# Two graph poolings of a GNN kernel: half turns that join two sources' edge counts in one two-byte number

## The chip, the cores and the metric

One core of a Trainium2 chip. The metric is the device time of one execution in microseconds (us). Engines: TensorE (PE), VectorE (DVE), ScalarE (ACT), GpSimd (POOL), and SyncE (SP), which issues DMAs. SBUF is on-chip memory of 128 partitions, PSUM holds TensorE's results in 8 banks of 512 four-byte columns per partition.

## The reference, cut to what matters

3,125 nodes with 128 features, 100,000 edges. A two-layer network runs first, then a graph U-Net: graph convolutions over all nodes, three times a pooling that keeps the better half of the nodes, and the way back up. Of the U-Net:

```python
for i in range(DEPTH):                      # DEPTH = 3
    x = gcn_conv(x, dn_W[i], dn_b[i], src, dst, mask, n)
    x = jax.nn.relu(bn_train(x, dn_g[i], dn_beta[i]))
    xs.append(x)
    k = int(RATIO * n)                      # RATIO = 0.5
    x2, src2, dst2, mask2, idx = topk_pool(x, pool_w[i], src, dst, mask, k)
    stack.append((src, dst, mask, idx, n))
    x, src, dst, mask, n = (x2, src2, dst2, mask2, k)
```

`topk_pool` keeps the `k` nodes with the highest score and the edges of which both ends are kept. `gcn_conv` sums neighbours' rows over the edges. 3,125 nodes become 1,562, then 781, then 390.

## The kernel before, in words

**The matrix of edges.** The edges are kept as a matrix of counts, `adj`: how many edges go from each source to each destination. A count is stored as count x 0.125 (`COUNT`) in one byte, `float8e4`; no count is above 15. Summing neighbours is then a product on TensorE. Level 0 has 25 tiles of 128 nodes, level 1 13 tiles, level 2 seven.

**A pooling** of level 0 or 1 must cut rows and columns of this matrix down to the kept nodes. Rows are picked by an indirect DMA from a table in device memory; columns become rows by turning the matrix, which is a matmul of each 128 x 128 block with the identity `ident_h`. So a packing runs in these steps, in `pack` on TensorE and in counterparts on the other engines:

1. GpSimd gathers the kept source rows from `both_table` (L854), 13 gathers at level 0 and 7 at level 1, in groups (`store_groups`: 5, 4 and 4 tiles; 4 and 3). At level 0 it then moves the nodes' features and keys out of the gathered rows (L869, L870).
2. *Half turns* (L2980): for each source tile `m` and each destination tile `d` one matmul with a gathered block as weights and the identity as moving data. 25 x 13 = 325 at level 0, 13 x 7 = 91 at level 1. They fill a PSUM bank with up to four blocks; that is a *unit* (`half_units`). Units go alternately to ScalarE (even numbers, banks 0 to 2) and VectorE (odd, banks 3 to 5), which copy them to one byte a count (L2258 and L1726). Level 0 has 82 such units, level 1 26.
3. SyncE stores the turned rows to `half_table` (L742), two DMAs for each group, each as soon as the units of its destination tiles are copied. At level 0 the table is 3,200 rows of 1,664 bytes, at level 1 1,664 rows of 896. Two buffers (`half_at`) serve the groups in turn, so at level 0 the copies of group 2 wait for the stores of group 0.
4. TensorE then does part of the skip connections' sums (`skip_sums`, L2887), 50 matmuls at level 0.
5. When all stores have landed, GpSimd gathers the kept destination rows from `half_table` (L854), 13 and 7 gathers; TensorE waits for them in pairs.
6. *Full turns* (L2989): 13 x 13 and 7 x 7 blocks with the identity again. For each target tile there are the units of four blocks that `gather_groups` gives: at level 0 four, with 512, 512, 512 and 128 columns, at level 1 two, with 512 and 384. Their numbers run on from the half turns, so the parity of the half units decides which engine takes which. `sum_degrees` (L2954) follows two tiles behind, with matmuls of one column.
7. Degrees' roots on VectorE, filling matmuls `spin` (L3009), and the sums of the next convolution (L3163).

**What sets the order.** Each engine has its own written program; semaphores join them. `act_turned` and `dve_turned` count copied units, `half_stored` counts landed stores, `src_gathered` and `rows_gathered` landed gathers, `rows_moved` GpSimd's moves. TensorE writes units strictly in turn and waits for a bank until its third unit back on that engine was copied. `region12` holds the gathered rows, `region34` the turned ones. `ident16` is the two-byte identity that the building of `adj` uses at the start, and nothing later.

## Time and profile before

| | us |
|---|---|
| median of three timed runs | 1006.67 |
| their range | 1004.84 to 1006.76 |
| the profiled execution, its own time | 1003.48 |
| its span in the profile | 1001.6 |
| PE busy in the span | 888.8 (89%) |
| DVE busy | 577.5 (58%) |
| ACT busy | 356.6 (36%) |
| POOL busy | 66.6 (7%) |

The times in the rows below are those of the profiled execution, in us from the start of its span. Busy shares are over the whole span; what a stage is worth is read in that stage. Level 0's packing lies between about 622 and 695 us, level 1's between about 743 and 791.

### The profile page before, as it was taken

Reading aid. Unit: us, or ns where it says so; the run is one execution under the profiler, and the core shown is the slowest. Engines: PE = TensorE matmul, PEld = TensorE weight load, DVE = VectorE, ACT = ScalarE, POOL = GpSimd, SP = SyncE. Lnnn points to the kernel's source line nnn. Section 1 sums busy time; section 2 is a strip of 40 time slices with the busy share of each in tenths; the row PEclk is TensorE's granted clock in tenths of the full one; section 3 lists DMA queues with packets and bytes.
Section 4 is the critical chain, followed back from the end, with each engine's and each line's share of the span. In section 5 each row is a group of like instructions: output and inputs, shape, how many; then the busy total and the mean of one; then the engine's idle time right before and its main releaser. Section 6 shows DMA issues by size and latency. Waiting matters only on the chain.

```text
span 1001.6 us, 16956 instructions
## 1 busy us (share of the span) xinstructions
PE 888.8 (89%) x6863; PEld 582.2 (58%) x6863; DVE 577.5 (58%) x1528; ACT 356.6 (36%) x1041; POOL 66.6 (7%) x89
## 2 busy tenths in 40 slices
PE   2247999998999999999999999998986878899997
PEld 1246666866755557775575575667544545456555
DVE  5889999987928934463231158457352654526211
ACT  0777777742661001464011041456204412112100
POOL 4100000000000000000000000513012100220000
PEclk9979999999999999999999999999999798999999
DMA  5010000009910002003000002786025100241002
GB/s 157 14 30 2 2 2 1 2 2 358 403 60 1 1 1 66 1 2 130 1 1 1 1 2 68 257 232 198 1 54 164 40 1 2 77 186 70 1 1 67
DMA packets 39438, 66.48 MB, mean 66 GB/s; under 512 B 3525, under 2 KB 27310, under 8 KB 38838
## 3 DMA queue, kind: packets, MB, share of 16 engines
q1 hardware_dynamic: 34464, 45.94, 13.3%
q0 software_dynamic: 4000, 17.73, 5.4%
q10 hardware_dynamic: 886, 1.61, 0.5%
q8 instruction: 58, 0.95, 0.4%
q14 instruction: 30, 0.25, 0.1%
HBM read 28.96 MB, written 36.32 MB: 65 GB/s over the span
## 4 chain that ended last, share of the span: by engine, by line
PE 61%; DVE 25%; ACT 5%; DMA 3%; issue 2%; POOL 1%; ACTq 0%; DVEq 0%; SPq 0%; POOLq 0%
PE psum L3163 26%; PE psum L2658 7%; PE psum L2546 7%; DVE region L1098 6%; DVE region L1124 5%; PE psum L2887 4%; DVE region L1726 2%; PE psum L2623 2%; PE psum L2445 2%; PE psum L3009 2%; DVE region L1110 2%; POOL region L854 1%; PE psum L3111 1%; DMA nodebuf<-in_x 1%; PE psum L2471 1%
## 5 line engine op out<-in xcount | busy, mean ns | idle before, releaser
L3163 PE MATMUL psum<-adj,region 128*128 128x448 fp8e4 (+1 forms) x1200 | 202.6, 329 | 1.1 <-DVE region L1965 1.0
L3163 PEld LDWEIGHTS psum<-adj,region 128*128 128x128 f16 x1200 | 116.5, 98 | 81.0 <-DVE region L1965 1.7
L2105 ACT ACTIVATE adj<-psum 128x400 fp8e4<-128x400 f32 x196 | 98.0, 504 | 40.0 <-PE psum L2480 29.7
L2471 PE MATMUL psum<-region 128*128 128x150 bf16 x784 | 86.3, 235 | 27.3 <-DVE region L1124 17.0
L2471 PEld LDWEIGHTS psum<-region 128*128 128x128 bf16 x784 | 60.8, 101 | 60.6 <-DVE region L1124 30.1
L2445 PE MATMUL psum<-adj,region 128*128 128x448 fp8e4 x350 | 90.4, 350 | 0.0
L1993 DVE SCALAR_TENSOR_TENSOR region<-psum,unfit,region 128x448 f32<-128x448 f32 (+3 forms) x34 | 20.1, 622 | 110.5 <-PE psum L3163 98.4
L3163 PE MATMUL psum<-region 128*128 128x448 fp8e4 (+3 forms) x452 | 77.1, 330 | 3.4 <-DVE region L1965 3.4
L1726 DVE CAST region<-psum 128x512 fp8e4<-128x512 f32 (+2 forms) x87 | 46.6, 598 | 55.7 <-PE psum L2989 28.3
L1098 DVE TENSOR_TENSOR region<-iota_lo,region 128x2560 bf16<-128x2560 bf16 x49 | 73.8, 1506 | 4.9 <-PE psum L2480 4.8
L2258 ACT ACTIVATE region<-psum 128x512 fp8e4<-128x512 f32 (+6 forms) x109 | 58.7, 593 | 47.6 <-PE psum L3050 17.6
L2887 PE MATMUL psum<-adj,nodebuf 128*128 128x448 fp8e4 x350 | 70.6, 353 | 0.0
L2658 PE MATMUL psum<-adj,region 128*128 128x448 fp8e4 x350 | 69.3, 355 | 0.0
L1124 DVE TENSOR_TENSOR region<-iota_key,region 128x2400 bf16<-128x2400 bf16 x48 | 68.3, 1424 | 0.0
L2546 PE MATMUL psum<-adj,region 128*128 128x448 fp8e4 x350 | 67.8, 353 | 0.1
L3163 PEld LDWEIGHTS psum<-region 128*128 128x128 f16 x452 | 43.9, 98 | 35.9 <-DVE region L1965 3.9
L854 POOL DMA_INDIRECT region<-both_table,node_of x20 | 18.9, 945 | 666.4 <-DVE node_of L1902 660.9
L1965 DVE SCALAR_TENSOR_TENSOR region<-psum,dcol,region 128x128 f16<-128x128 f32 x82 | 22.8, 345 | 63.9 <-ACT region L2258 63.9
L2351 ACT ACTIVATE region<-region,bn 128x512 f32<-128x512 f32 (+7 forms) x16 | 14.2, 948 | 124.3 <-DVE bn L2034 124.3
L2258 ACT ACTIVATE region<-psum,dcol 128x128 f16<-128x128 f32 x82 | 23.1, 377 | 86.3 <-PE psum L3111 81.6
L2546 PEld LDWEIGHTS psum<-adj,region 128*128 128x128 f16 x350 | 34.2, 98 | 30.4
L2658 PEld LDWEIGHTS psum<-adj,region 128*128 128x128 f16 x350 | 34.4, 99 | 29.9 <-issue 0.4
(390 smaller groups left out, 1343.6 us busy)
## 6 DMA issues: line engine op xcount, KB each, us to landing
both_table<-adj SPq DMA_DIRECT2D x1, 10000.0 KB, 28.8
adj_table<-adj SPq DMA_DIRECT2D x1, 10000.0 KB, 54.8
region<-dk_dram SPq DMA_DIRECT2D x2, 1568.0 KB, 7.4
both_table<-region SPq DMA_DIRECT2D x1, 2704.0 KB, 9.6
half_table<-region SPq DMA_DIRECT2D x2, 832.0 KB, 5.2
xs_dram<-nodebuf SPq DMA_DIRECT2D x1, 1600.0 KB, 5.2
nodebuf<-xs_dram SPq DMA_DIRECT2D x1, 1600.0 KB, 6.3
half_table<-region SPq DMA_DIRECT2D x2, 768.0 KB, 5.6
```

Of the source, the lines that this page charges most:

```text
L854: pool.indirect_dma_start(out=to, out_offset=None, in_=table, in_offset=bass.IndirectOffsetOnAxis(ap=rows, axis=0)).then_inc(signal, DMA)
L1098: nc.vector.tensor_tensor(hot_lo[:, r], iota_lo[:].rearrange("p (o n) i -> p o n i", o=1).broadcast_to((P, HOT_COLS // 2, P, 2)), lo_of.br ...
L1124: nc.vector.tensor_tensor(hot_key[:, r, 0:2, :, 0:n, :].rearrange("p c j n i -> p (c j) n i"), iota_key[:, MIDDLE:MIDDLE + n, :].rearrange ...
L1726: v.tensor_copy(to, source, saturate=False).then_inc(dve_turned, 1)
L2105: nc.scalar.activation(adj_dests[:, :, 2 * WIN * q:2 * WIN * (q + 1)], psum[:, q % BUILD_BANKS, 0:2 * KEYS].rearrange("p (j t) -> p t j", ...
L2258: copy = lambda to, source, **k: nc.scalar.activation(to, source, ACT.Copy, **k)
L2445: last = pe.matmul(psum[:, 6 + b % 2, 0:BLOCK], parts0[:, t, k, :], adj[:, t * PAD + b * BLOCK:t * PAD + (b + 1) * BLOCK], start=(n == 0), ...
L2471: pe.matmul(bank[:, i * KEYS + k0:i * KEYS + k1], hot_lo[:, r, c * BATCH_PAIRS + j, :, i], hot_key[:, r, c, j, k0 - keys_at(b == BATCHES - ...
L2546: last = pe.matmul(psum[:, b, 0:BLOCK], weight(t, k), adj[:, t * PAD + b * BLOCK:t * PAD + (b + 1) * BLOCK], start=(t == 0 and k == 0), st ...
L2658: last = pe.matmul(psum[:, b, 0:BLOCK], parts1[:, t, k, P:2 * P], adj[:, t * PAD + b * BLOCK:t * PAD + (b + 1) * BLOCK], start=(t == 0 and ...
L2887: last = pe.matmul(psum[:, bank + b, 0:width], skip_parts[level][:, t, k, :], rows, start=(t == 0 and k == 0), stop=(t == LEVEL_TILES[leve ...
L3163: last = pe.matmul(psum[:, b if b < BLOCKS else LAST_BANK, 0:width], here[:, t, k, :], rows, start=(t == 0 and k == 0), stop=(t == n_src - ...
```

## The change

A half turn no longer multiplies with the identity (128 x 128) but with a matrix `join` of 128 x 64: column `i` has 1 / 0.125 in row `2i` and 256 / 0.125 in row `2i + 1`. One result is therefore count of source `2i` + 256 x count of source `2i + 1`, a whole number that is stored in two bytes (`U16`). Its two bytes are the two counts, as whole numbers in a byte each, in the order in which they lay before: the half table keeps its size and layout. Read as `float8e4`, a byte with the whole number n below 16 is n / 512, so the full turns multiply by 512 x 0.125 (`CODE * COUNT`) when they are copied and give count x 0.125 as before.

- A unit of half turns still has up to 512 columns, which are now eight blocks: two destination tiles of four source tiles, or eight of one.
- `join` lies in the bytes of `ident16`, written by two VectorE instructions at level 0's `pick`.
- Group 2 of level 0 is turned into `region12`, over source rows of group 0, and waits for the first two `rows_moved` instead of `half_stored`.
- GpSimd moves features and keys group by group (six instructions for two).

```diff
-        units += [(g, d, 1, 0, min(n, 4)) for d in range(LEVEL_TILES[level])]
+        units += [(g, d, min(2, tiles - d), 0, min(n, 4)) for d in range(0, tiles, 2)]
         if n > 4:
-            units += [(g, d, count, 4, n - 4) for d, count in fours(LEVEL_TILES[level])]
+            units += [(g, d, min(8, tiles - d), 4, n - 4) for d in range(0, tiles, 8)]
...
+        join = ident16[:, 0:P // 2].bitcast(F16)
+        ROWS_MOVED = 2 * len(store_groups(0))
...
+            if level == 0 and g == 2:
+                return region12[:, 0:LEVEL_TILES[0] * words].rearrange("p (d w) -> p d w", w=words)
...
-                to = half_rows(level, g).bitcast(FP8)[:, d0:d0 + count, at * P:(at + n) * P]
-                return e, k, bank, to, psum[:, bank, 0:count * n * P].rearrange("p (d n) -> p d n", d=count)
+                to = half_rows(level, g).bitcast(U16)[:, d0:d0 + count, at * P // 2:(at + n) * P // 2]
+                return e, k, bank, to, psum[:, bank, 0:count * n * P // 2].rearrange("p (d n) -> p d n", d=count)
...
-                        for g in range(len(store_groups(0))):
+                        for g, (m0, n) in enumerate(store_groups(0)):
                             pool.wait_ge(src_gathered[g], src_arrived(0, g))
-                        pool.tensor_copy(packed_rows[1][:, :, 0:P], gathered_rows[0][:, :, 0:P]).then_inc(rows_moved, 1)
-                        pool.tensor_copy(packed_keys, gathered_rows[0][:, :, P:P + 4]).then_inc(rows_moved, 1)
-                        pool.wait_ge(rows_moved, 2)
+                            pool.tensor_copy(packed_rows[1][:, m0:m0 + n, 0:P], gathered_rows[0][:, m0:m0 + n, 0:P]).then_inc(rows_moved, 1)
+                            pool.tensor_copy(packed_keys[:, m0:m0 + n, :], gathered_rows[0][:, m0:m0 + n, P:P + 4]).then_inc(rows_moved, 1)
+                        pool.wait_ge(rows_moved, ROWS_MOVED)
...
-                            g = half_units(level)[u][0]
-                            dve.wait_ge(half_stored[g % 2], half_saved(level, g - 2))
+                            dve.wait_ge(rows_moved, 2)
                         dve.wait_ge(dve_turn_done, k + 1)
-                        v.tensor_copy(to, source, saturate=False).then_inc(dve_turned, 1)
+                        if u < len(half_units(level)):
+                            v.tensor_copy(to, source).then_inc(dve_turned, 1)
+                        else:
+                            v.tensor_scalar(to, source, CODE * COUNT, None, ALU.mult, saturate=False).then_inc(dve_turned, 1)
...
+                        step(v.tensor_scalar(join, ident_h[:].rearrange("p (n i) -> p n i", i=2)[:, :, 0], 1.0 / COUNT, None, ALU.mult))
+                        mark(v.scalar_tensor_tensor(join, ident_h[:].rearrange("p (n i) -> p n i", i=2)[:, :, 1], 256.0 / COUNT, join, ALU.mult, ALU.add))
...
-                            copy(to, source, saturate=False).then_inc(act_turned, 1)
+                            if u < len(half_units(below)):
+                                copy(to, source).then_inc(act_turned, 1)
+                            else:
+                                copy(to, source, scale=CODE * COUNT, saturate=False).then_inc(act_turned, 1)
...
-                                at = ((d - d0) * n + m - m0) * P
-                                last = pe.matmul(psum[:, bank, at:at + P], src_block(below, m).bitcast(FP8)[:, d * P:(d + 1) * P], ident_h[:],
+                                at = ((d - d0) * n + m - m0) * P // 2
+                                last = pe.matmul(psum[:, bank, at:at + P // 2], src_block(below, m).bitcast(FP8)[:, d * P:(d + 1) * P], join,
```

VectorE's order in the packing of level 0 before, from the picked node numbers through the half turns into the full turns; a row gives line, operation, tiles, shape and how many in a row:

```order
L1902 TENSOR_SCALAR node_of<-psum 128x13
L1726 CAST region34<-psum 128x512 x12
L1726 CAST region34<-psum 128x4x128 x3
L1726 CAST region34<-psum 128x128
L1726 CAST region34<-psum 128x512 x25
L1726 CAST region12<-psum 128x4x128
L1726 CAST region12<-psum 128x128
```

And now the same place:

```order
L1912 TENSOR_SCALAR node_of<-psum 128x13
L1732 CAST region34<-psum 128x2x256 x6
L1732 CAST region34<-psum 128x8x64 x2
L1732 CAST region34<-psum 128x512 x6
L1732 CAST region34<-psum 128x256
L1732 CAST region12<-psum 128x512 x6
L1734 TENSOR_SCALAR region12<-psum 128x4x128 x26
```

41 half-turn copies became 21, the last six of which go to `region12`. In the full turns VectorE had large and small units in alternation (512 and 128 columns, one of each for every tile); now it has all 26 of one size, 512, because the number of half units is odd, and ScalarE has one of 512 and one of 128.

TensorE's order at the same place before, from the skip sums ahead of the half turns to the first full turns:

```order
L2887 MATMUL psum<-adj,nodebuf 128x448 x64
L2980 MATMUL psum<-ident_h,region12 128x128 x325
L2887 MATMUL psum<-adj,nodebuf 128x448 x50
L2989 MATMUL psum<-ident_h,region12 128x128 x26
L2954 MATMUL psum<-ones_col,region12 128x1 x12
```

And now:

```order
L2899 MATMUL psum<-adj,nodebuf 128x448 x64
L2992 MATMUL psum<-ident16,region12 128x64 x325
L2899 MATMUL psum<-adj,nodebuf 128x448 x50
L3001 MATMUL psum<-ident_h,region12 128x128 x26
L2966 MATMUL psum<-ones_col,region12 128x1 x12
```

The 325 half turns keep their number and place and have half the columns (`ident16` is where `join` lies); nothing moved past them.

## Rows read from the trace of the kernel before

**Rows 1.** The page, busy time by engine.
```profile
PE 888.8 (89%) x6863; PEld 582.2 (58%) x6863; DVE 577.5 (58%) x1528; ACT 356.6 (36%) x1041; POOL 66.6 (7%) x89
```

**Rows 2.** Chain that ended last, level 0: start us, us, what.
```profile
658.27 7.27 DVE region L1726 x12
665.60 4.32 DMA half_table<-region
...
670.69 0.97 POOL region L854
...
684.44 3.73 DMA region<-half_table,node_of
...
688.21 0.90 PE psum L2989 x13
...
690.97 0.90 DVE region L1726 x2
```

**Rows 3.** The same chain at level 1.
```profile
761.00 6.94 DVE region L1726 x13
...
768.01 4.06 DMA half_table<-region
...
785.82 5.18 PE psum L3009 x14
```

**Rows 4.** Timeline, level 0's half turns: start, us, engine, line, operation, [idle before].
```profile
639.68 1.68 ACT L2258 ACTIVATE region<-psum,unfit 128x448 f32<-128x448 f32 x3 [17.67 <-PE psum L2887]
...
640.37 17.77 PE L2980 MATMUL psum<-ident_h,region 128*128 128x128 f16 x249 [0.72 <-ACT region L2258]
...
641.03 16.43 DVE L1726 CAST region<-psum 128x512 fp8e4<-128x512 f32 x28 [13.29 <-PE psum L2980]
...
644.58 12.40 ACT L2258 ACTIVATE region<-psum 128x512 fp8e4<-128x512 f32 x22
...
648.79 1.57 POOL L869 COPY region<-region 128x1664 f32<-128x1664 f32 x1 [4.35 <-DMA region<-both_table,node_of]
...
649.57 16.39 SPq L742 DMA_DIRECT2D half_table<-region  x6
...
657.66 6.85 ACT L2258 ACTIVATE region<-psum 128x512 fp8e4<-128x512 f32 x12 [0.68 <-DMA half_table<-region]
...
664.02 9.62 PE L2887 MATMUL psum<-adj,nodebuf 128*128 128x448 fp8e4 x50
```

**Rows 5.** Sums by stretch: busy us (count) by engine, PEclk, DMA share, GB/s.
```profile
644.00:648.00 4.00, 4.00 (x57) 3.02 (x56) 4.00 (x8) 4.00 (x9) 0.44 (x1) 1.00 0.89 358
648.00:650.40 2.40, 2.29 (x33) 1.67 (x31) 2.40 (x6) 2.29 (x5) 1.61 (x2) 1.00 0.03 7
650.40:661.00 10.60, 10.33 (x147) 8.02 (x145) 10.40 (x18) 9.91 (x19) 0.17 (x1) 1.00 1.14 326
661.00:667.00 6.00, 6.00 (x60) 3.85 (x58) 4.53 (x8) 3.50 (x6) 0.00 (x0) 1.00 0.71 199
```

**Rows 6.** Timeline of TensorE, level 0's first full turns and degree sums.
```profile
675.25 1.62 PE L2989 MATMUL psum<-ident_h,region 128*128 128x128 f16 x26 [1.61 <-DMA region<-half_table,node_of]
...
677.04 0.44 PE L2954 MATMUL psum<-ones_col,region 128*128 128x1 f16 x12 [0.16 <-issue]
```

**Rows 7.** Sums by stretch, level 1's full turns and the dense sums behind.
```profile
776.90:785.60 8.70, 7.22 (x96) 6.62 (x96) 3.90 (x7) 4.18 (x7) 3.43 (x4) 0.50 0.27 66
785.60:790.90 5.30, 5.30 (x22) 2.21 (x21) 4.25 (x18) 3.49 (x12) 0.94 (x1) 0.51 0.28 77
```

**Rows 8.** Timeline of TensorE, level 1's full turns.
```profile
776.92 1.65 PE L2989 MATMUL psum<-ident_h,region 128*128 128x128 f16 x14 [6.25 <-DMA region<-half_table,node_of]
...
779.27 0.93 PE L2989 MATMUL psum<-ident_h,region 128*128 128x128 f16 x7 [0.25 <-DMA region<-half_table,node_of]
779.99 0.35 PE L2954 MATMUL psum<-ones_col,region 128*128 128x1 f16 x6
...
780.23 0.91 PE L2989 MATMUL psum<-ident_h,region 128*128 128x128 f16 x7
```

More of the change, by code:

```diff
@@ L30 @@
 U32 = mybir.dt.uint32
+U16 = mybir.dt.uint16
 P = 128
@@ L112 @@
 BOTH_ROW = (932, 550)
+CODE = 512.0
 assert all(BOTH_ROW[lv] >= ROW[lv] // 4 + NODE_ROW[lv] for lv in range(2))
@@ L136, in half_units @@
 def half_units(level):
-    units = []
+    units, tiles = [], LEVEL_TILES[level]
     for g, (m0, n) in enumerate(store_groups(level)):
-        units += [(g, d, 1, 0, min(n, 4)) for d in range(LEVEL_TILES[level])]
+        units += [(g, d, min(2, tiles - d), 0, min(n, 4)) for d in range(0, tiles, 2)]
         if n > 4:
-            units += [(g, d, count, 4, n - 4) for d, count in fours(LEVEL_TILES[level])]
+            units += [(g, d, min(8, tiles - d), 4, n - 4) for d in range(0, tiles, 8)]
     return units
@@ L2307, in _ @@
                             if u < len(half_units(below)) and half_units(below)[u][0] >= 2:
-                                g = half_units(below)[u][0]
-                                act.wait_ge(half_stored[g % 2], half_saved(below, g - 2))
+                                act.wait_ge(rows_moved, 2)
                             act.wait_ge(act_turn_done, k + 1)
-                            copy(to, source, saturate=False).then_inc(act_turned, 1)
+                            if u < len(half_units(below)):
+                                copy(to, source).then_inc(act_turned, 1)
+                            else:
+                                copy(to, source, scale=CODE * COUNT, saturate=False).then_inc(act_turned, 1)
                         if below < PACKINGS:
                             if level == 1:
-                                act.wait_ge(rows_moved, 2)
+                                act.wait_ge(rows_moved, ROWS_MOVED)
                             else:
```

## The prediction

> **What bounds the kernel now.** I read the page's first lines, then the chain that ended last in the two packing stages, then the timeline and the sums by stretch there. TensorE is busy 89% of the span [rows 1], but the change touches none of its long sums. It touches two places where the chain leaves TensorE. At level 0 [rows 2] the chain goes through VectorE's copies of half turns (until 665.54), the last store of the half table (4.32 us, landed 669.92), the first gather of stored rows at 670.69, eleven gathers further to 684.44 (13.75 / 11 = 1.25 us each, GpSimd's issue), a landing of 3.73 us, and the last full turns to 691.87. At level 1 [rows 3] it is the same in small: copies from 761.00, the store landed 772.07, and after gathers and full turns the sums of L3009 from 785.82.
>
> In the half turns of level 0 two engines copy out alternate units. VectorE makes 28 copies in 16.43 us, and each lasts 0.68 by itself, so one begins every (16.43 - 0.68) / 27 = 0.58 us [rows 4]; at level 1 13 of them take 6.94 [rows 3], and I count 0.60 for each of 512 columns and 0.47 for each of 384. ScalarE keeps step, since TensorE writes the units in turn. TensorE could go faster: 26 identity matmuls of the full turns begin within 1.62 - 0.22 = 1.40 us, one every 56 ns [rows 6]. 325 of them would be 18.2 us; the stage takes 24.5. So the copies set the pace, with a wait of 0.68 us before 657.66 for the first stores to free a buffer [rows 4].
>
> The DMA queues are the next limit. The source gathers keep them at 358 GB/s until about 648, then they stand at 7 GB/s until the first store moves at 650.4, run full at 326 GB/s to 661, and have holes after it (199 GB/s) since the last group is copied late [rows 5].
>
> **The change, part by part.**
>
> *Half the copies.* A unit still has 512 columns but holds eight blocks instead of four. Level 0 goes from 82 units to 43 (17, 13, 13 by group), level 1 from 26 to 14. No row shows a copy to two-byte integers. The nearest are ScalarE's to one byte (22 in 12.40 us, 0.56 each) and to four bytes (3 in 1.68, 0.56 each) [rows 4], so output width costs nothing visible on either side of two bytes; I take 0.60 us a pair of units, VectorE's pace. The other bound is double, which would leave the stage as it is.
>
> *Matmuls of 64 columns.* Between 56 ns (128 columns) and 25 ns (1 column: 12 in 0.44 us, the last 0.16 [rows 6]). A pair of units has 16: 0.40 to 0.90 us. Half way it is 0.65, and 64 columns being half of 128 puts it nearer 0.5. I take the copies' 0.60. At 56 ns the stage would last 18.2 us, still ahead of what the DMA queues need (below).
>
> The Trainium skill ("TensorE: Matmul & The Clock Gate", Back-to-back issue gap) speaks against the change here: in a stream of weight load and matmul pairs both ops set the spacing, some 81 ns at 128 columns. Halving the columns would then save little, and 325 x 81 ns = 26 us would leave level 0 with no gain. The trace does not bear that out: 56 ns with a weight load before each, 25 ns for one column.
>
> *When things then happen at level 0.* TensorE starts at 640.37 as now. The first store needs unit 15, VectorE's seventh: 641.03 + 6 x 0.60 + 0.68 = 645.3 instead of 649.57. Groups 0 and 1 are out by about 650; group 2's rows have landed by 648.79 (GpSimd's copy starts then [rows 4]), some tenths later with stores beside them; the last copy ends at 641.03 + 20 x 0.60 + 0.68 = 653.7, say 654 to 655. So from 645.3 on the queues always have work. The half table of level 0 is 3,200 rows x 1,664 bytes = 5.32 MB; at 326 GB/s that is 16.3 us. Counting the gathers' last bytes to 648.2 and everything behind them without a hole: 664.5, landed 664.8, against 669.92. That is 5.1 us. The last store alone would allow 654.5 + 4.3 = 658.8, so the queues decide, not the copies: of some 11 us taken off the copies only 5.1 reach the chain. Bounds: the two holes filled only in part, 3.5; a slightly better rate with more stores queued, 5.8.
>
> *The third group's place.* It goes into region12, over source rows already turned, and waits for GpSimd's move of group 0's rows instead of for the first stores. GpSimd's move of all thirteen blocks takes 1.57 us [rows 4]; five of them 0.6. Its last gather is out 4.35 us before that move, at 644.4 [rows 4], so group 0 is moved by 645.5, some five microseconds before it is asked for. Six moves instead of two cost GpSimd nothing that shows: it then waits for the stores until 664.8. The 0.7 us wait at 657.6 is in the 5.1.
>
> *The full turns.* They get a multiplication in the same pass; I price it at nothing (same elements, same engines). But 43 is odd, so VectorE now takes the two large groups that ScalarE took: 26 copies of 512, 1.20 us for each target tile, against 1.25 between gathers. It keeps up until the end, where three tiles stand at once: now TensorE needs 1.05 us for each (13 x 56 ns and 13 x 25 ns [rows 6]; the last three take from 688.21 to 691.87 [rows 2]), then VectorE 1.20. Cost 0.4 us (0.15 to 0.6).
>
> *The joining matrix.* Two small VectorE operations before the scores of level 0, where VectorE waits for TensorE's first products: nothing; without that cover 0.3 us.
>
> *Level 1.* VectorE's 13 copies become 3 of 512, 3 of 384 and a short one: the end moves from 767.94 to about 764.7. Bytes are 1,664 x 896 = 1.49 MB, 4.6 us, from 762.6 at the earliest; the last store alone takes 4.06. Landed about 769.0 instead of 772.07: 3.0 us (2.0 if the matmuls stay at 56 ns, 3.4 at best). Nothing flips here: 14 is even.
>
> *The clock.* TensorE now goes from the half turns straight into 50 sums of L2887 (to 673.64) and waits only 1.61 us for the first stored rows [rows 4, 6]. After the change it ends them at about 664 and the rows come at 670.1, so it waits 6 to 7 us. At level 1 such a wait stands in the trace: TensorE idle 6.25 us before 776.92 [rows 8], the granted clock 0.50 (1.2 GHz) through the full turns to 785.6 and on to 790.9, inside the dense sums of L3009 [rows 7]. I expect the fall at level 0. Level 0 has 13 matmuls a tile, not 7, so TensorE is asked for more per gather; its first two tiles have 26 back to back. If the clock is back at 1.00 within the first three or four tiles, the backlog is made up before the last gathers land, for some 0.1 us.
>
> Sum: -5.1 + 0.4 + 0.1 - 3.0 = -7.6, and I keep 0.4 for what the clock may cost beyond that: -7.2. From the profiled execution's 1003.48 us that gives 996.3; it lies 3.2 us under the median 1006.67, so the predicted median is 999.5.
>
> **The rivals.**
>
> *The clock stays at 0.50 through level 0's full turns, and it is slower.* At level 1 at 0.50 seven matmuls begin over 0.72 us (103 ns each) and the seven one-column ones over 0.24 (34 ns) [rows 8]. A level 0 tile would take 13 x 103 + 13 x 34 ns = 1.78 us, more than the 1.25 between gathers: TensorE becomes the bound, 2 x 1.34 + 11 x 1.78 = 22.3 us from 670.1, then the last copies: about 693.7 instead of 691.87. Then the dense sums at half speed: at level 1 5.18 us for 14 where full speed would need about half [rows 3], 2.4 us more. Level 0 is 4.2 us worse than now, level 1 gives 3.0 back: +1.2, 1007.9, up to 1009.5 if the low stretch runs on. The point from which it decides lies behind the full turns: low up to the last tile is still -1.2, low 2.4 us of sums further is +1.2. For it: the low stretch of level 1, through work much like this. Against: the busier TensorE. The same page of the Trainium skill (HAM oscillation) says that idle gaps bring the half rate back and sustained work releases it; level 1's rows agree with the first half, and it makes this rival likelier, not dearer. Chance 0.22: 0.12 of it within 0.2%, 0.07 slower by more, 0.03 faster (low for a part only).
>
> *The queues don't take the stores earlier.* The stores mix with the source gathers from 645.3, delay group 2's rows, and run at the 199 GB/s that [rows 5] has later. Then level 0 gives 2 us or less and level 1 its 3: -4.5, 1002.2. For it: small rows of 512 bytes. Against: 326 GB/s over 10.6 us with the same rows. Chance 0.15, all faster.
>
> *The copies don't get shorter.* Two-byte output, or the 64-column matmul with its weight load, costs double. Both stages stay as they are and the flip costs 0.4: 1006.7 to 1007. Only the widths above speak against it. Chance 0.05, 0.01 of it slower by over 0.2%.
>
> The forecast has 0.58.
>
> **How the numbers follow.** 0.2% is about 2 us, what a measurement of this kernel can tell from no change. Forecast 996.8 to 1002 by the bounds (5.8 or 3.5 at level 0, 3.4 or 2.0 at level 1). The range needs a fifth left out: from 996.8, which drops the best corner, to 1007.0, which takes in the queue case and half of the clock case. Faster 0.58 + 0.15 + 0.03 = 0.76; same 0.12 + 0.04 = 0.16; slower 0.07 + 0.01 = 0.08.
>
> **What would show it.** Right: the first L742 store at about 645.3 and the last landing at 664 to 666; DMA over 300 GB/s without a hole between; the last half-turn copy at 653 to 655; TensorE idle 6 us before the full turns; level 1's landing 3 us after its own last copy moved by 3. Wrong: copies of over 0.8 us, matmuls of half turns 56 ns apart or more, a hole in the DMA after 648, or clock 0.50 until past the last tile of level 0, which would put the end near or above the old time.

## The result, and the profile after

The changed kernel takes 1000.62 us in the median of 14 runs (994.5 to 1003.4); the kernel before, on the same chip and in turn with it, 1004.56 (14 runs). The ratio is 0.9956, 95% interval [0.9935, 0.9976]: 4.4 us faster (the two medians by themselves differ by 3.9). The prediction said 999.5 and faster, by 7.2 us. The median hits better than the gain does, since the kernel before ran 2.1 us under the three runs that the prediction started from.

The profiled execution took 994.5 us (span 992.6, mean clock 0.979), 9.0 us under that of before, and it is the fastest of the 14. Five stretches add up to the difference, each read from the same event in both traces: 0.5 us ahead of the half turns, 3.1 in level 0's packing, 0.5 between the levels, 1.7 in level 1's packing, and 3.1 at the third pooling, near 821 to 832 us, which has no half turns in it. There the granted clock is all that differs: the trace of before has a stretch at half speed and the one of after has none.

The kernel before, sums by stretch (busy us (count) of PE, PEld, DVE, ACT, POOL, then PEclk, DMA share, GB/s):
```profile
824.80:832.00 7.20, 6.71 (x48) 3.21 (x46) 4.27 (x17) 2.15 (x7) 0.00 (x0) 0.53 0.01 2
```
After, the same place:
```profile
820.50:827.50 7.00, 6.78 (x35) 3.51 (x33) 3.72 (x10) 2.92 (x8) 0.00 (x0) 1.00 0.00 0
```
This stretch comes and goes among kernels that are alike there. From level 1's last copy of full turns to the end it takes 215.2 to 217.5 us in the eight traces that have a stretch at half clock here, and 213.1 to 213.2 in the six that have none. So the profiles' 9.0 us overstates the change; 3.1 + 1.7 = 4.8 us is its own part, and the 4.4 of the ratio agrees.

Level 0, timeline of after (to be set against [rows 4]; start, us, engine, line, operation, [idle before]):
```profile
639.82 4.25 PE L2992 MATMUL psum<-ident,region 128*128 128x64 f16 x125 [0.73 <-ACT region L2268]
...
640.50 8.80 DVE L1732 CAST region<-psum 128x512 uint16<-128x512 f32 x15 [13.32 <-PE psum L2992]
640.70 3.92 ACT L2268 ACTIVATE region<-psum 128x512 uint16<-128x512 f32 x9
...
644.86 14.62 SPq L748 DMA_DIRECT2D half_table<-region  x6
...
649.02 3.20 PE L2992 MATMUL psum<-ident,region 128*128 128x64 f16 x100 [0.45 <-DMA region<-both_table,node_of]
...
649.75 3.68 DVE L1732 CAST region<-psum 128x512 uint16<-128x512 f32 x6 [0.46 <-POOL keys L876]
...
652.06 3.38 PE L2899 MATMUL psum<-adj,nodebuf 128*128 128x448 fp8e4 x17
655.79 6.40 PE L2899 MATMUL psum<-adj,nodebuf 128*128 128x448 fp8e4 x33 [0.35 <-issue]
...
666.39 0.97 POOL L860 DMA_INDIRECT region<-half_table,node_of  x1 [16.68 <-DMA half_table<-region]
...
670.92 2.93 PE L3001 MATMUL psum<-ident_h,region 128*128 128x128 f16 x26 [8.73 <-DMA region<-half_table,node_of]
```
15 copies take 8.80 us, 0.58 apart as before: output of two bytes costs nothing. The 64-column matmuls begin (4.25 - 0.2) / 124 = 33 ns apart. Copies end at 653.43 (predicted 653.7), 13.6 us after the first matmul, where they took 25.2. The first store issues at 644.86 (predicted 645.3). All of that is 11.6 us off the copies. The landing, against the first matmul, comes only 3.75 us earlier: 665.62 - 639.82 = 25.80, before 669.92 - 640.37 = 29.55. SyncE's six issues last 14.62 us. In the kernel before each takes 0.36 to 0.38 us of the engine; here, one by one, 0.36, 1.92, 4.08, 2.55, 2.71 and 2.40. The profile names nothing that they wait for. That the queue has no room for them is an inference: the first one is always short, and in e4_oldwait and e5_double (below), where the last group comes late, the last two take 0.36 again.

The chain that ended last, after, level 0 (start us, us, what; to be set against [rows 2]):
```profile
642.92 5.96 DMA region<-both_table,node_of
...
652.84 1.35 SPq L748
...
654.28 2.71 SPq L748
...
657.08 8.54 DMA half_table<-region
...
666.39 0.97 POOL region L860
...
677.67 3.95 DMA region<-half_table,node_of
...
682.11 6.08 DVE region L1734 x10
```
VectorE's twelve copies of half turns, 7.27 us of the chain, are gone from it. In their place stand the last source gather (landed 648.88), seven copies of ScalarE (649.51 to 652.84) and two issues of SyncE, and the last store has grown from 4.32 us to 8.54: it is issued early and lies in the queue behind others. At the end VectorE is behind, with ten copies of full turns in a row.

Sums by stretch, after (to be set against [rows 5, 7]):
```profile
648.00:650.40 2.40, 1.66 (x52) 1.56 (x52) 1.94 (x5) 1.40 (x3) 0.77 (x2) 1.00 1.12 342
650.40:663.40 13.00, 11.44 (x109) 6.37 (x104) 3.04 (x6) 3.06 (x7) 0.00 (x0) 1.00 1.17 316
663.40:665.30 1.90, 0.00 (x0) 0.00 (x0) 0.00 (x0) 0.00 (x0) 0.00 (x0) 1.00 0.48 126
667.50:670.90 3.40, 0.00 (x0) 0.01 (x1) 0.00 (x0) 0.00 (x0) 2.63 (x3) 0.50 0.59 149
670.90:674.30 3.40, 3.38 (x43) 3.40 (x44) 2.50 (x4) 1.62 (x4) 2.49 (x4) 0.52 0.55 164
674.30:688.20 13.90, 12.82 (x286) 11.62 (x282) 13.52 (x23) 8.42 (x22) 6.24 (x7) 1.00 0.46 125
757.60:766.20 8.60, 5.12 (x77) 4.51 (x73) 2.76 (x6) 5.69 (x11) 0.00 (x0) 1.00 0.79 239
```
The hole before 650.4 is filled, 342 GB/s for 7. From there on the queues move 316 GB/s, not the 326 of [rows 5], and in the last 1.9 us 126. The granted clock falls in TensorE's 8.73 us of idling and is back 3.4 us into the full turns.

Level 1, the same chain (to be set against [rows 3]):
```profile
756.81 3.56 DVE region L1732 x7
760.43 5.81 DMA half_table<-region
...
779.93 4.44 PE psum L3021 x14
```
Seven copies take 3.56 us where thirteen took 6.94. The last store takes 5.81 where it took 4.06, so half of what the copies gave goes there.

### The profile page after: what moved, and what is told of

Read it like the earlier page. It is cut to its first block, busy times and chain, and to the rows that moved or that the text cites. A ratio compares the mean times of both kernels' runs of the same rounds, so it can differ in the third digit from the quotient of the medians.

```text
span 992.6 us, 16847 instructions
## 1 busy us (share of the span) xinstructions
PE 872.1 (88%) x6863; PEld 572.1 (58%) x6863; DVE 567.3 (57%) x1504; ACT 337.8 (34%) x1016; POOL 67.2 (7%) x93
## 4 chain that ended last, share of the span: by engine, by line
PE 59%; DVE 25%; ACT 6%; DMA 5%; issue 3%; POOL 2%; SPq 0%; ACTq 0%; DVEq 0%; POOLq 0%
PE psum L3175 27%; PE psum L2670 7%; PE psum L2558 7%; DVE region L1104 6%; DVE region L1130 5%; PE psum L2899 3%; POOL region L860 2%; PE psum L2635 2%; PE psum L2457 2%; DVE region L1116 2%; DMA half_table<-region 1%; PE psum L3123 1%; PE psum L3021 1%; ACT region L2268 1%; DMA nodebuf<-in_x 1%
## 5 line engine op out<-in xcount | busy, mean ns | idle before, releaser
L2483 PE MATMUL psum<-region 128*128 128x150 bf16 x784 | 86.2, 235 | 27.4 <-DVE region L1130 17.0
L2268 ACT ACTIVATE region<-psum 128x128 fp8e4<-128x128 f32 (+8 forms) x84 | 40.1, 536 | 57.3 <-PE psum L3001 25.6
L2899 PEld LDWEIGHTS psum<-adj,nodebuf 128*128 128x128 f16 x350 | 33.7, 101 | 28.4 <-issue 1.3
## 6 DMA issues: line engine op xcount, KB each, us to landing
both_table<-region SPq DMA_DIRECT2D x1, 2704.0 KB, 10.8
```

Of the source, the lines that this page charges most:

```text
L2268: copy = lambda to, source, **k: nc.scalar.activation(to, source, ACT.Copy, **k)
L2483: pe.matmul(bank[:, i * KEYS + k0:i * KEYS + k1], hot_lo[:, r, c * BATCH_PAIRS + j, :, i], hot_key[:, r, c, j, k0 - keys_at(b == BATCHES - ...
L2899: last = pe.matmul(psum[:, bank + b, 0:width], skip_parts[level][:, t, k, :], rows, start=(t == 0 and k == 0), stop=(t == LEVEL_TILES[leve ...
```

## The experiments

Twelve runs in three sets of four, each set on one chip with the kernel before in turn among them (its medians 1005.54, 1005.12 and 1005.16 us). The changed kernel was run again in two sets, and one experiment twice. Times in us from the traces count from the first half-turn matmul of the level. "Landed" is GpSimd's first gather of stored rows.

| kernel | ratio [95%] | median (runs) | level 0 copies end | landed | first dense sum after | level 1 landed |
|---|---|---|---|---|---|---|
| before | 1 | 1004.56 (14) | 25.2 | 30.3 | 54.7 | 12.5 |
| changed | 0.9956 [0.9935, 0.9976] | 1000.62 (14) | 13.6 | 26.6 | 51.5 | 10.8 |
| e0_again | 0.9943 [0.9921, 0.9964] | 999.3 (8) | 16.2 | 27.4 | 52.8 | 10.9 |
| e11_control | 0.9947 [0.9926, 0.9969] | 1000.44 (7) | 14.4 | 27.3 | 53.3 | 10.8 |
| e1_fill | 0.9969 [0.995, 0.9987] | 1002.2 (12) | 14.1 | 26.8 | 51.2 | 11.0 |
| e2_even | 0.9909 [0.9887, 0.993] | 995.09 (5) | 16.5 | 27.8 | 51.8 | 10.9 |
| e9_even_again | 0.9961 [0.994, 0.9981] | 1000.95 (10) | 14.5 | 27.3 | 51.2 | 10.9 |
| e7_even_fill | 0.9937 [0.9912, 0.9962] | 999.34 (6) | 14.0 | 28.1 | 52.7 | 11.1 |
| e3_level0 | 0.9956 [0.9938, 0.9973] | 999.97 (12) | 14.1 | 27.3 | 52.8 | 12.4 |
| e4_oldwait | 0.9915 [0.9893, 0.9936] | 996.59 (5) | 20.3 | 27.6 | 53.3 | 10.8 |
| e5_double | 1.0009 [0.9988, 1.0031] | 1005.17 (12) | 25.5 | 30.5 | 55.0 | 10.3 |
| e8_held | 1.0015 [0.9998, 1.0032] | 1006.2 (12) | 15.7 | 34.6 | 59.9 | 10.9 |
| e6_wide | 0.9906 [0.9883, 0.9929] | 996.1 (6) | 13.8 | 24.1 | 48.1 | 9.7 |
| e10_wide_later | 0.9921 [0.9889, 0.9952] | 997.09 (6) | 14.5 | 24.9 | 48.8 | 9.7 |

Read it with one caution. e2_even and e9_even_again are the same kernel, and their ratios lie 0.005 apart with intervals that don't meet. A difference of that size between two rows can't be put down to an edit by the ratios alone; the interval of one set is too narrow. Much of it goes with the clock. In the 29 executions of the changed kernel on record the time falls by 5.3 us for each 0.01 of mean granted clock (correlation -0.84), in 64 of the kernel before by 5.2 us (-0.76). e2_even's five have a mean clock of 0.974 and e9_even_again's ten 0.966 to 0.967, which by that line is 3.9 of the 5.9 us between their medians.

**The changed kernel again (e0_again, e11_control).**

> The changed kernel itself once more, on the chip of the three below, so that they can be read against it. Both theories: 0.9956 within 0.002; its traces show the same stages as the first one's, 26.6 us from the first half turn to the first gather of stored rows at level 0 and 10.8 at level 1, with another pattern of half clock.

> The changed kernel again, as the partner of the three above on their chip: ratio 0.9945 within 0.002, mean clock 0.970.

0.9943 and 0.9947 beside 0.9956: the result stands. The traces differ more than the times do. In e0_again TensorE waits 2.21 us in the middle of the half turns, for nothing that the profile names, and behind the gap the clock falls. The stop comes at the same instruction, ahead of the 222nd half turn, in all three traces of the changed kernel: 0.42, 2.21 and 1.20 us.

Timeline of TensorE, e0_again:
```profile
640.09 4.25 PE L2992 MATMUL psum<-ident,region 128*128 128x64 f16 x125 [0.73 <-ACT region L2268]
644.50 3.63 PE L2992 MATMUL psum<-ident,region 128*128 128x64 f16 x96 [0.16 <-DVE region L1732]
650.34 4.75 PE L2992 MATMUL psum<-ident,region 128*128 128x64 f16 x104 [2.21 <-issue]
654.93 9.62 PE L2899 MATMUL psum<-adj,nodebuf 128*128 128x448 fp8e4 x50
```
Sums by stretch, e0_again:
```profile
647.90:650.30 2.40, 0.23 (x8) 0.20 (x5) 1.33 (x3) 0.86 (x2) 0.66 (x2) 1.00 1.07 341
651.00:654.40 3.40, 3.40 (x72) 3.40 (x70) 2.61 (x5) 2.39 (x5) 0.00 (x0) 0.54 1.14 329
```
The copies end 2.6 us later for it and the stores land 0.9 later: the queues had work all the while.

**TensorE kept busy in its wait (e1_fill).** Products that nobody reads (the identity with 448 columns of `adj`), 38 at level 0 and 34 at level 1, in the wait for the stored rows.
```
 skip_sums(1..)
+pe.wait_ge(skip_out, SKIP_OUT[1]); spin(38)
 ...
 skip_rows
+pe.wait_ge(skip_kept, SKIP_GROUPS[1]); spin(34)
```


> The changed kernel, with matmuls that nobody reads in TensorE's wait before the full turns: 38 of 448 columns at level 0 and 34 at level 1 (7.2 and 6.4 us at full clock). Nothing is left out. Theory: the wait of 8.7 us lets the granted clock fall to 0.50, and in most executions it stays there for most of level 0's full turns; the profiled one, with 6.8 us at 0.50, was a lucky one. Then the ratio to the kernel before falls from 0.9956 to about 0.990, the mean clock is 0.985 or more in every execution, and L3021 of level 1 takes 2.7 instead of 4.4 us. Rival: the stretch of half clock costs nothing since the gathers set the pace, and the spread between executions is the DMA's: ratio 0.994 to 0.997, spread as before.

Sums by stretch, e1_fill, the wait and the first full turns of level 0:
```profile
660.00:674.00 14.00, 13.20 (x70) 6.66 (x69) 0.00 (x0) 0.63 (x1) 2.69 (x3) 1.00 0.81 211
```
At level 0 the clock does what was wanted: 1.00 through the full turns, and a mean of 0.978 for 0.969 over the runs. The time doesn't follow: 0.9969, and the expectation missed (0.990, mean 0.985 or more). Level 0's full turns and their copies take 16.7 us from the first one's start with the clock kept up, and 17.0 to 17.9 in the five traces with the same copies in which it falls. So the fill gives 0.3 to 1.2 us there: the gathers, 1.25 us apart, let TensorE make up most of 3 to 6 us at half clock before the last one. Level 1 takes some of it back. The clock falls there all the same, 3 us into the full turns, the 14 sums behind them are no shorter (4.84 us; after 4.58), and from the first half turn to the last full turn it takes 23.3 us (24.0 in e7_even_fill) where the changed kernel takes 22.7. Why it does stays open.

Timeline of TensorE, e1_fill, behind level 1's full turns:
```profile
784.04 4.84 PE L3027 MATMUL psum<-adj,ident_h 128*128 128x448 fp8e4 x14
```
After, the same place:
```profile
779.79 4.58 PE L3021 MATMUL psum<-adj,ident_h 128*128 128x448 fp8e4 x14
```

**The flip undone (e2_even, e9_even_again, e7_even_fill).** The last unit that holds two destination tiles is cut in two, so that level 0 has 44 and VectorE keeps the small groups of the full turns. e7_even_fill adds the products of e1_fill.
```
+if len(units) % 2:
+    g, d, count, at, n = units[-2]
+    units[-2:-1] = [(g, d, 1, at, n), (g, d + 1, 1, at, n)]
```


> The changed kernel with one unit of two destination tiles at level 0 cut into two, so that there are 44 half units and ScalarE has the large groups of the full turns again. Theory (the prediction's 0.4 us): the last full-turn copy at level 0 comes 0.4 us earlier after the last gather's landing, with a few tenths more if backlog stands behind VectorE; ratio 0.995. Rival: ScalarE's or TensorE's own pace sets the end and nothing moves: L3001 to L2966's last at the same distance, within 0.1 us.

> The kernel of e2_even once more beside the changed kernel, since its ratio of 0.9909 was better than its trace explains. Theory that the flip costs what its stages show, 0.1 us at full clock and 0.6 to 1.3 at half: 1 us under the changed kernel of the same call. Rival: the flip also keeps the clock low longer in many executions (mean clock 0.974 against 0.969 without and with it): 3 to 4 us under, mean clock 0.004 higher again.

> Both e1_fill and e2_even: ScalarE has the large groups again, and TensorE's waits are filled. Theory: from the first full turn to the last copy of level 0 it takes 16.4 us or less, and the mean clock is 0.975 or more; against the changed kernel on this chip -1 us for the packings, and what the fill gives behind them. Rival: the filling matmuls, which run beside the last stores, cost what they give; ratio as the changed kernel's.

e2_even alone would have read as 3 to 4 us; its repeat took that back. e9_even_again lies 0.5 us above e11_control with a mean clock of 0.966 to 0.967 for 0.970, so neither of its two forecasts came. In the traces the full turns and their copies take 16.4 and 16.2 us here, and 17.3, 17.7 and 17.0 in the three traces of the changed kernel, all five with a fall of the clock. Where the clock is up through the full turns it is 16.6 and 16.9 without the flip (before, e7_even_fill) and 16.7, 16.8 and 16.9 with it (e1_fill, e4_oldwait, e5_double). So the flip costs nothing visible by itself and about 1 us when TensorE is slow, and no ratio here can tell 1 us. e7_even_fill's forecast of 16.4 us or less missed; its mean clock, 0.9795, and its ratio, close to e0_again's on the same chip, fit its rival.

**Level 1 left as it was (e3_level0).** Joined units for level 0 alone; level 1 keeps the old units, copies and 128 columns.
```
+JOINED = (0,)
 ...
+    if level not in JOINED:
+        for g, (m0, n) in enumerate(store_groups(level)):
+            units += [(g, d, 1, 0, min(n, 4)) for d in range(tiles)]
 ...
+        return units
 ...
+width = P // 2 if below in JOINED else P
```

> The changed kernel with level 1 as it was before: identity, one byte a count, 26 half units, no scale; level 0 keeps the joined counts. Theory: level 0 gives about 3 us and level 1 about 1.6, so level 1's last store lands 1.6 us later after its first half turn than in the changed kernel (11.7 us against 10.1), and the ratio is about 0.997. Rival: level 1's stage is set by its DMAs alone, and level 1's packing takes as long as in the changed kernel.

Level 1's rows land 12.4 us after its first half turn, as before, for 10.8: that is what its half of the change gives, 1.6 us. The ratio, 0.9956 where 0.997 was expected, doesn't show 1.6 us.

**The third group's place (e4_oldwait).** Group 2 has the new place but waits for group 0's stores, as it did in the old one.
```
+dve.wait_ge(half_stored[g % 2], half_saved(level, g - 2))
 ...
+act.wait_ge(half_stored[g % 2], half_saved(below, g - 2))
```


> The changed kernel in which the copies of level 0's group 2 wait for group 0's stores as well, as they did before, though the buffer is free. Theory that the DMA queues set level 0: the copies end some microseconds later, but the last store lands within 0.5 us of the changed kernel's 665.6, so the third group's new place gave nothing; ratio 0.9956. Rival: the early copies of group 2 are what fills the queues, and the landing moves 2 to 4 us later: ratio 0.998 to 1.000.

Timeline of VectorE, e4_oldwait:
```profile
653.46 0.42 DVE L1734 CAST region<-psum 128x256 uint16<-128x256 f32 x1 [0.20 <-PE psum L2996]
660.07 2.51 DVE L1734 CAST region<-psum 128x512 uint16<-128x512 f32 x4 [6.18 <-DMA half_table<-region]
```
The last copies stand 6.18 us and end at 20.3 us for 13.6. The rows land at 27.6, inside the 26.6 to 28.1 of the kernels without the wait. The new place buys nothing that reaches the chain. The ratio, 0.9915, is under all three of the changed kernel, which nothing in this trace explains; its mean clock, 0.975 for 0.969 to 0.970, goes the same way as in e2_even.

**Every half turn of level 0 twice (e5_double).** 650 matmuls for 325.
```
+for again in range(2 if below == 0 else 1):
     last = pe.matmul(psum[:, bank, at:at + P // 2], ..., join, start=True, stop=True)
```

> The changed kernel with every half turn of level 0 written twice (the second writes the same result again): 650 matmuls of 64 columns for 325. Theory that the DMA queues set level 0: the half turns take some 19 us instead of 13.6, and the first gather of stored rows still comes 26.6 to 27.8 us after the first half turn; ratio as the changed kernel's within 0.002. Rival that TensorE or the copies set it: it moves 4 to 5 us later, ratio about 1.000.

Timeline of TensorE, e5_double:
```profile
639.93 6.85 PE L2993 MATMUL psum<-ident,region 128*128 128x64 f16 x229 [0.73 <-ACT region L2268]
647.75 3.78 PE L2993 MATMUL psum<-ident,region 128*128 128x64 f16 x123 [0.97 <-issue]
651.84 3.78 PE L2993 MATMUL psum<-ident,region 128*128 128x64 f16 x124 [0.30 <-issue]
658.36 3.78 PE L2993 MATMUL psum<-ident,region 128*128 128x64 f16 x124 [2.75 <-issue]
663.25 1.62 PE L2993 MATMUL psum<-ident,region 128*128 128x64 f16 x50 [1.11 <-issue]
```
(6.85 - 0.2) / 228 = 29 ns a matmul, and then a stop about every 124 of them, up to 2.75 us, with no tile to wait for. Each stop ends 1.3 to 1.5 us behind the end of a packet of the instruction queue (1.6 in after and e0_again); in the page of after that queue has 58 packets, 0.95 MB, 16 KB each. So one such packet seems to hold the code of some 124 pairs of weight load and matmul. The whole gain is gone: 1.0009, as the rival had it, though level 1's rows land no later than in the changed kernel. The expected landing, 26.6 to 27.8, missed, because the first store came 3.7 us later and not only the last copies: rows land 21.8 us after the first store, and 21.1 us in before and 21.5, 22.4 and 22.3 in the three traces of the changed kernel.

**Stores held back (e8_held).** SyncE sends level 0's first store when all copies are done.
```
+if lv == 0:
+    sp.wait_ge(act_turned, (len(units) + 1) // 2)
+    sp.wait_ge(dve_turned, len(units) // 2)
```


> The changed kernel, but SyncE sends level 0's first store only when the last half turn of level 0 is copied. Theory that TensorE's code loads stand behind the stores: without stores beside them the 325 half turns have no wait for issue over 0.7 us outside the wait for sources, and the last copy ends 13.0 to 13.7 us after the first half turn (13.6 to 16.5 in five traces with stores beside them); the stores then take 16 to 17 us by themselves, and the first gather of stored rows comes 30.5 to 31.5 us after the first half turn, ratio about 1.000. Rival: the waits for issue have nothing to do with the stores and come as before (one of 1 to 2.4 us).

Timeline of TensorE, e8_held:
```profile
649.57 0.28 PE L2995 MATMUL psum<-ident,region 128*128 128x64 f16 x4 [1.50 <-DVE region L1735]
650.07 4.62 PE L2995 MATMUL psum<-ident,region 128*128 128x64 f16 x100 [0.22 <-DMA region<-both_table,node_of]
```
Sums by stretch, e8_held:
```profile
651.00:654.30 3.30, 3.30 (x70) 3.30 (x68) 2.57 (x4) 2.49 (x5) 0.00 (x0) 0.53 0.03 5
656.90:673.60 16.70, 7.25 (x39) 3.52 (x36) 0.00 (x0) 0.63 (x1) 0.00 (x0) 0.83 1.13 316
```
With no gather beside them the stores move in 16.64 us (5.32 MB, 320 GB/s), the bound that the prediction took. In the changed kernel the same stores take 18.35 from their first packet to their last (19.1 in its two other traces). The expectation that TensorE would then have no stop missed: it stands 1.50 us ahead of the same 222nd half turn, right behind the source gathers (350 GB/s until 647, 15 GB/s while it stands), and the clock falls behind it with the queues almost empty. The instruction packet started at 647.16, still among the gathers. So it is not the stores alone that keep it waiting, if waiting is what it does. Landing missed too (34.6 for 30.5 to 31.5): the first store went out only at 15.8 us.

**Wider store groups (e6_wide, e10_wide_later).** Two groups for level 0's three and one for level 1's two, so that the pieces have 896 and 768 bytes for 640 and 512. In both, level 0 has 46 half units, an even number, so the flip is undone as well. e10_wide_later also holds the load of dk_dram until level 1's stores have landed.
```
-{13: [(0, 5), (5, 4), (9, 4)], 7: [(0, 4), (4, 3)]}
+{13: [(0, 7), (7, 6)], 7: [(0, 7)]}
 ...
+wide = 8 // (n - 4)
+for d in range(0, tiles, wide):
+    units += [(g, c, min(2, tiles - c), 0, 4) for c in range(d, min(d + wide, tiles), 2)]
+    units.append((g, d, min(wide, tiles - d), 4, n - 4))
```


> The changed kernel with fewer and wider pieces in the half table: level 0 in two groups of 7 and 6 source tiles (pieces of 896 and 768 bytes, 6,400 instead of 9,600), level 1 in one of 7 (896 bytes, 1,664 instead of 3,328). The same bytes. Theory A, the queues' time goes by pieces, about 600 per us: level 0's stores take some 11 us instead of 17, and the first gather of stored rows comes some 23 us after the first half turn instead of 26.6, with TensorE and the gathers of sources next in line; level 1's comes 1 to 2 us earlier; ratio about 0.990. Theory B, it goes by bytes at 320 GB/s: the first store starts 3 us later, since its group is larger, and the landing comes 1 to 3 us later; ratio 0.998.

> e6_wide, and the load of a row of level 1 (781 KB from dk_dram) waits until level 1's last store has landed instead of running beside it. Theory that it shares the queues with the last store: level 1's first gather of stored rows comes 9.0 us or less after its first half turn (9.7 in e6_wide), and nothing behind waits for the load. Rival: it starts behind the store's pieces in the queues and takes nothing from them: 9.7. Ratio 0.989 to 0.991 either way.

Sums by stretch, e6_wide, from the first store to the last:
```profile
651.30:662.00 10.70, 9.29 (x199) 7.09 (x194) 7.64 (x15) 6.72 (x15) 1.00 (x2) 1.00 1.08 351
662.00:668.40 6.40, 6.33 (x34) 3.25 (x34) 0.00 (x0) 0.00 (x0) 0.00 (x0) 1.00 0.83 262
```
17.2 and 17.8 us of stores for 18.35 to 19.1, rows landed 1.7 to 3.3 us earlier against TensorE's start at level 0 and 1.1 at level 1. TensorE starts 1.2 to 1.6 us later, since seven gathers must be there and not five; from the first gather's issue to the stored rows it is 37.6 and 38.0 us, and 38.5 to 39.3 in the changed kernel. Two thirds of the pieces (6,400 for 9,600) would take 12.2 us if pieces alone set the pace; bytes do, for the most part. At level 0 it is not even shown that the width helps: source gathers move beside the stores for 0.8 and 1.4 us here and for 1.8 to 2.3 in the changed kernel, and e8_held's narrow pieces, with no gather beside them, took 16.6 us. At level 1 one group for two, all pieces 896 bytes wide, brings the stores from 7.1 us to 6.2. The load held back changes nothing (9.7 both). Against the chain of before, 1.9 us at level 0 and 1.2 at level 1 (e6_wide, its later start taken off) beyond the change's 4.8 make 7.9 us, 0.992, so the traces fit the ratios; 1.0 of the 1.9 is in the full turns and their copies (16.3 us for 17.3), where the flip is undone. By its traces it is the best version found. The ratios alone can't say so, since e2_even and e4_oldwait had 0.9909 and 0.9915.

## Why the prediction was right, and where its sizes were off

*Half the copies, 64 columns: right.* 0.58 us a unit, uint16 at the price of one byte, matmuls 29 to 33 ns apart within bounds of 25 and 56. The rivals "the copies don't get shorter" and the rule of the Trainium skill ("TensorE: Matmul & The Clock Gate", Back-to-back issue gap) are both out here: 125 pairs of weight load and matmul ran 33 ns apart. At level 0, though, a pair seems to cost more than its own time. Faster matmuls use up their code faster, and the stops of e5_double would be the price when it isn't there.

*Stores ahead, -5.1 us: the right mechanism, mis-sized; 3.75 in the trace.* The prediction had "everything behind them without a hole" at 326 GB/s. There was no hole, but from 650.4 us 13.0 us at 316 GB/s and 1.9 at 126 move 4.11 + 0.24 = 4.35 MB, for which 326 GB/s would need 13.3 us: 1.5 us of the 14.9 are lost, 1.2 of them in the last 1.9. Perhaps the shares of the last stores don't end together; no view here shows it. e8_held shows that 16.6 us is to be had with the gathers out of the way, but then the stores start too late. The other traces of the changed kernel land later still (27.3 and 27.4), so 2.9 to 3.75 is the size, around the lowest bound of 3.5. Its own sentence "the queues decide, not the copies" is borne out twice: e4_oldwait ends its copies 6.7 us later and lands within the spread, and landing follows the first store by 21.1 to 22.4 us in before, e5_double and all three traces of the changed kernel (22.6 in e4_oldwait).

*The third group's place: costs nothing, gives nothing* (e4_oldwait). The prediction put the 0.7 us wait in its 5.1; nothing shows it.

*The flip, +0.4: right in size, together with the clock.* VectorE ends with ten copies in a row as forecast; nothing visible at full clock, about 1 us at low clock. In after the two together cost 0.65 us (17.26 us of full turns and copies for 16.61), where the sum has 0.4 + 0.1 and 0.4 more kept; of the 3.75 us of the landing 3.1 are left behind level 0's full turns.

*The clock, +0.1 and 0.4 kept.* It fell as forecast, in an idle time of 8.73 us (predicted 6 to 7), and came back 3.4 us into the full turns, within the first three tiles. The rival that had it stay low did not come: even in e8_held, where 6 us of the full turns are at half clock, they take 17.6 us for the changed kernel's 17.3. The gathers, 1.25 us apart, set the pace. The prediction priced a low tile at 1.78 us, but a low stretch covers a few tiles, and TensorE has caught up before the last rows come (in after it waits 0.48 us for them at 681.67). Over the runs, 0.969 to 0.970 is the changed kernel's mean against 0.975 to 0.976 for before in the same sets, some 10 to 12 us more at half clock per execution (0.005 to 0.006 x 1000 / 0.5). The new low stretch around level 0's full turns, 6.8 to 10.2 us in the three traces, is most of it. Raising the mean to 0.978 (e1_fill) or 0.9795 (e7_even_fill) bought nothing measurable, though between executions of one kernel 0.01 of mean clock goes with 5.3 us. So it matters where the low stretch lies: at the third pooling it cost 3.1 us of 6.8, in level 0's full turns at most 1.2 of 6.8 to 10.2. That the same holds in the runs without a trace is argued, not shown.

*Level 1, -3.0 us: mis-sized; 1.6* (e3_level0 and the trace alike). The copies end 3.0 us earlier, as the sum has it (3.2). The term that failed is "the last store alone takes 4.06", on which the landing at 769.0 rests: it took 5.81 us. Behind it is "4.6 us" for 1.49 MB: the stores' packets took 7.1 us (758.50 to 765.64, 209 GB/s; 239 in the stretch with the other load's). In the kernel before they took 8.2, spread out by the copies, so the transfers had far less to give than the prediction took. The stage was moved off the copies and onto transfers in small pieces (512 and 384 bytes). e10_wide_later shows, with wide pieces, that the load beside it is not to blame, and e6_wide that one group of wider pieces gives back 1.1. What share is the piece's size and what the short run itself stays open.

The sum by measured terms: -3.1 (level 0 with flip and clock) - 1.7 = -4.8 us, beside -4.4 by the ratio. That total is the one of the rival in which the queues don't take the stores earlier (-4.5), and the rival isn't it: it had 199 GB/s and 2 us or less at level 0, where 316 and 3.1 came, and 3 us at level 1, where 1.7 did. What is right in it is that stores and source gathers delay one another: the gathers end 8.7 us after TensorE's start for 7.9.

One figure of the forecast doesn't follow from its own terms: with 5.8 and 3.4 us the sum is -5.8 - 3.4 + 0.9 = -8.3, a lower end of 998.4 and not 996.8.

## What to carry to other kernels

When copies are halved ahead of a transfer, the gain is not the copies' time but how much earlier the first store can start, and it ends where the queue's bytes end: work out bytes over the rate with other traffic beside them, and reckon the last two microseconds at less than half of that rate (126 GB/s for 316 here). Read a single profiled execution stage by stage, from a common event, before comparing totals: here a third of the 9 us between two profiles was a clock stretch far from the change. Put the mean clock beside each time as well, since two sets of runs of one kernel differed by 5.9 us, mostly with it. And repeat a version that seems 0.3% better than expected before explaining it.

## What the runs showed of the hardware that was not expected

- TensorE seems to stand for its own code: 0.3 to 2.75 us, about every 124 pairs of weight load and matmul, while gathers or stores fill the DMA queues or right behind them (after 0.42, e0_again 2.21, e11_control 1.20, e5_double 2.75, e8_held 1.50). That it is the code is inferred from the packets of the instruction queue that end 1.3 to 1.6 us before. In the half turns of the kernel before, at some 70 ns a matmul, TensorE's longest stop is 0.27 us. The Trainium skill ("DMA: Bandwidth & Descriptors", Queues, rings and completion order) says that each DMA engine takes turns among its queue rows, a whole packet at a time. The trace agrees in so far as the packets ahead of the stops move among gathers or stores; no run here shows the turns themselves.
- After such a stop the granted clock fell to 0.54 for 3.4 us although TensorE worked through the whole of them (e0_again 651.0 to 654.4, 3.40 of 3.40 us busy). 64-column matmuls behind a gap did not keep it up. In e9_even_again, behind a stop of 1.83 us at the same place, it did not fall.
- SyncE can stand in its own issue, up to 4.08 us in after for a store that takes it 0.36 us elsewhere; it happens where stores are issued right behind one another (e4_oldwait's late last two take 0.36).
- Stores in pieces of 640 and 512 bytes ran at 279 to 290 GB/s with source gathers beside their start and at 320 without (e8_held); in pieces of 896 and 768 bytes at 300 and 310 with fewer gathers beside them. What lies beside a store mattered more here than the width of its pieces.
